# Score products of a batch as one step over four banks of PSUM, with new order lists and another set of whole chunks

## What was changed

A score step now makes all sixteen heads of a batch: for each of the four tiles (c) it makes the four heads (j) one after another, without a wait, each head j in a bank of its own, so that tile c lies in column block c of four adjacent banks. It takes banks 0 to 3 or 4 to 7 at once, waits for both pairs of queries and keys, and signals once. The readers of the scores (B, and M in attention 2) wait for the whole step and read with a stride across four banks. PSUM is one tensor of eight banks. The lists of all engines have another order. The chunks K.1.0 to K.1.3 and O.1.1 become whole; O.2.0, F.0.12 and F.0.3 become split. The number of split chunks made in advance, the bank lags and the order of the loads change too. The lists of ScalarE, VectorE and GpSimd are left out below.

```diff
--- before.py
+++ after.py
@@ -26,76 +26,72 @@
 BIG = 3.4028234663852886e38
 
 PE_ORDER = """
-Z.0.1.0 Z.0.1.1 Z.0.0.0 Z.0.0.1 q.0.1.0 q.0.0.1 q.0.0.2 q.0.1.2 q.0.0.0 K.0.0 K.0.1 q.0.0.3 q.0.1.1 S.0.0.0.0
-q.0.1.3 S.0.0.0.1 K.0.3 K.0.2 S.0.0.0.2 S.0.1.0.0 S.0.0.0.3 S.0.0.1.0 S.0.1.1.0 S.0.1.0.1 S.0.0.1.1 S.0.1.1.1
-S.0.1.0.2 S.0.1.1.2 S.0.0.1.2 S.0.1.1.3 S.0.0.1.3 S.0.1.0.3 V.0.0.3 V.0.0.1 V.0.0.0 V.0.0.2 T.0.0.1 V.0.1.0 K.1.0
-V.0.1.2 T.0.0.0 K.1.2 K.1.1 V.0.1.1 K.2.0 T.0.0.3 A.0.0.1 A.0.0.0 T.0.0.2 V.0.1.3 T.0.1.3 A.0.0.3 A.0.0.2 O.0.0.1
-O.0.0.0 T.0.1.2 T.0.1.1 T.0.1.0 O.0.0.3 O.0.0.2 K.2.1 A.0.1.2 A.0.1.3 K.1.3 Z.1.0.1 A.0.1.0 Z.1.0.0 A.0.1.1 O.0.1.3
-O.0.1.2 O.0.1.1 O.0.1.0 q.1.0.1 q.1.0.2 q.1.0.3 q.1.0.0 Z.1.1.1 Z.1.1.0 S.1.0.1.0 S.1.0.0.0 S.1.0.1.1 S.1.0.0.1
-S.1.0.1.2 S.1.0.0.2 S.1.0.1.3 S.1.0.0.3 V.1.0.0 q.1.1.3 V.1.0.3 q.1.1.1 V.1.0.1 V.1.0.2 q.1.1.0 q.1.1.2 T.1.0.2
-S.1.1.0.0 S.1.1.1.0 S.1.1.0.1 S.1.1.1.1 S.1.1.0.2 S.1.1.1.2 S.1.1.0.3 S.1.1.1.3 V.1.1.3 T.1.0.3 V.2.0.1 V.1.1.1
-V.2.0.2 V.1.1.0 T.1.0.0 A.1.0.3 T.1.0.1 A.1.0.2 V.1.1.2 V.2.0.3 T.1.1.1 T.1.1.3 A.1.0.0 A.1.0.1 O.1.0.3 O.1.0.0
-O.1.0.2 T.1.1.2 T.1.1.0 A.1.1.1 O.1.0.1 A.1.1.3 A.1.1.2 A.1.1.0 V.2.0.0 O.1.1.2 O.1.1.0 O.1.1.3 O.1.1.1 Z.2.0.0
...
+Z.0.1.0 Z.0.0.0 Z.0.0.1 Z.0.1.1 q.0.0.3 q.0.0.0 q.0.0.2 q.0.0.1 K.0.2 K.0.0 K.0.1 K.0.3 q.0.1.3 S.0.0 V.0.0.3
+q.0.1.1 q.0.1.0 q.0.1.2 V.0.0.1 V.0.0.2 V.0.0.0 S.0.1 V.0.1.3 V.0.1.1 T.0.0.0 V.0.1.2 K.1.1 K.1.0 T.0.0.3 V.0.1.0
+K.1.3 T.0.0.2 T.0.0.1 A.0.0.0 A.0.0.3 A.0.0.2 A.0.0.1 T.0.1.1 T.0.1.2 T.0.1.0 O.0.0.3 O.0.0.2 O.0.0.0 O.0.0.1
+T.0.1.3 A.0.1.1 A.0.1.0 A.0.1.2 A.0.1.3 K.1.2 O.0.1.1 Z.1.0.1 O.0.1.3 Z.1.0.0 O.0.1.2 O.0.1.0 q.1.0.2 q.1.0.0
+q.1.0.1 q.1.0.3 Z.1.1.0 Z.1.1.1 S.1.0 q.1.1.0 V.1.0.3 V.1.0.2 q.1.1.1 q.1.1.3 V.1.0.1 q.1.1.2 V.1.0.0 S.1.1 T.1.0.0
+T.1.0.3 V.1.1.3 V.1.1.0 K.2.2 V.1.1.2 T.1.0.1 V.1.1.1 T.1.0.2 A.1.0.0 A.1.0.1 A.1.0.3 A.1.0.2 O.1.0.1 O.1.0.0
+T.1.1.3 O.1.0.2 O.1.0.3 T.1.1.2 T.1.1.1 T.1.1.0 A.1.1.3 A.1.1.2 A.1.1.1 A.1.1.0 O.1.1.2 O.1.1.1 Z.2.0.1 Z.2.0.0
+O.1.1.3 O.1.1.0 K.2.1 h.0.0.0 h.0.0.3 Z.2.1.0 Z.2.1.1 h.0.0.1 h.0.1.2 h.0.1.0 h.0.1.3 H.0.11 H.0.9 H.0.7 H.0.5
+F.0.0.3 F.0.0.0 H.0.8 F.0.1.3 F.0.1.11 h.0.1.1 F.0.1.0 H.0.6 F.0.0.9 F.0.0.11 H.0.4 H.0.13 F.0.1.9 F.0.0.8 H.0.10
...
+V.2.0.0 S.2.1 T.2.0.1 T.2.0.0 V.2.0.1 V.2.0.2 V.2.1.2 V.2.0.3 V.2.1.0 V.2.1.1 V.2.1.3 T.2.0.2 T.2.1.2 T.2.0.3
...
 """
...
 WHOLE = """
-F.0.12 F.0.3 H.0.0 H.0.1 H.0.2 H.0.3 H.1.0 H.1.1 H.1.2 H.1.3 O.0.0 O.0.1 O.1.0 O.1.2 O.1.3 O.2.0 O.2.2 O.2.3 Q.0.0
-Q.0.1 Q.0.2 Q.0.3 Q.1.0 Q.1.1 Q.1.2 Q.1.3 Q.2.0 Q.2.1 Q.2.2 Q.2.3
+H.0.0 H.0.1 H.0.2 H.0.3 H.1.0 H.1.1 H.1.2 H.1.3 K.1.0 K.1.1 K.1.2 K.1.3 O.0.0 O.0.1 O.1.0 O.1.1 O.1.2 O.1.3 O.2.2
+O.2.3 Q.0.0 Q.0.1 Q.0.2 Q.0.3 Q.1.0 Q.1.1 Q.1.2 Q.1.3 Q.2.0 Q.2.1 Q.2.2 Q.2.3
 """
 RAW_SLOTS = 14
 SPLIT_SLOTS = 14
@@ -103,10 +99,10 @@
 H_SLOTS = 6
 PROBS = 6
 PT_SLOTS = 3
-SPLIT_LEAD = 6
-BANK_LAG = {'S': 5, 'T': 1, 'G': 2}
-SP_FIRST = 'x0 enc0 w0 w1 w2 w3 w4 w5 enc1 w6 masks w7 w8 w9'
-SP_LATER = {21: 'row4', 29: 'row0', 31: 'row3', 40: 'row1', 60: 'row2'}
+SPLIT_LEAD = 7
+BANK_LAG = {'S': 3, 'T': 0, 'G': 11}
+SP_FIRST = 'x0 w0 w1 w2 w3 w4 w5 enc0 w6 w7 w8 w9 masks enc1'
+SP_LATER = {12: 'row2', 23: 'row0', 39: 'row1', 59: 'row4', 82: 'row3'}
 
 
 ORDERS = {"pe": PE_ORDER.split(), "act": ACT_ORDER.split(), "dve": DVE_ORDER.split(), "pool": POOL_ORDER.split()}
@@ -186,14 +182,6 @@
 W_SLOT, W_BEFORE = slots_of(SPLIT_ORDER, lambda c: LAST_AT[c], SPLIT_SLOTS)
 
 
-def fills_of(step):
-
-    if kind_of(step) == "S":
-        g, b, pair, _ = numbers(step)
-        return [name("S", g, b, 2 * pair + i) for i in range(2)]
-    return [fill_of(step)]
-
-
 def fill_of(step):
     kind, n = kind_of(step), numbers(step)
     if kind in ("K", "Q"):
@@ -202,7 +190,7 @@
         return name(kind, n[0], n[1], n[2] // 2)
     if kind in ("V", "O", "F"):
         return name({"F": "G"}.get(kind, kind), n[0], n[1])
-    if kind == "T":
+    if kind in ("S", "T"):
         return step
     if kind == "A":
         return name("A", n[0], n[1], n[2] // 2)
@@ -219,22 +207,43 @@
           "H": "GE"}
 FILLS, FILL_END = [], {}
 for _k, _s in enumerate(ORDERS["pe"]):
-    for _f in fills_of(_s):
+    _f = fill_of(_s)
+    if _f is not None:
         if _f not in FILL_END:
             FILLS.append(_f)
         FILL_END[_f] = _k
-BANK, BANK_BEFORE = slots_of(FILLS, lambda f: FILL_END[f] + BANK_LAG.get(kind_of(f), 0), 8)
+
+
+def banks_of(fills):
+
+    held = [(-1, None)] * 8
+    first, before = {}, {}
+    for fill in fills:
+        left = (FILL_END[fill] + BANK_LAG.get(kind_of(fill), 0), fill)
+        if kind_of(fill) == "S":
+            half = min((0, 4), key=lambda h: max(held[h:h + 4])[0])
+            took = range(half, half + 4)
+        else:
+            took = [min(range(8), key=lambda j: held[j][0])]
+        first[fill] = took[0]
+        before[fill] = sorted({held[j][1] for j in took} - {None})
+        for j in took:
+            held[j] = left
+    return first, before
+
+
+BANK, BANK_BEFORE = banks_of(FILLS)
 FIRST_OF_FILL = {}
 for _s in ORDERS["pe"]:
-    for _f in fills_of(_s):
-        FIRST_OF_FILL.setdefault(_f, _s)
-
-
-def reader_of(fill):
+    FIRST_OF_FILL.setdefault(fill_of(_s), _s)
+
+
+def readers_of(fill):
     if kind_of(fill) == "S":
 
-        return name("B" if numbers(fill)[0] < 2 else "M", *numbers(fill))
-    return name(READER[kind_of(fill)], *numbers(fill))
+        tiles = [name("B" if numbers(fill)[0] < 2 else "M", *numbers(fill), c) for c in range(KC)]
+        return [max(tiles, key=lambda t: AT["dve"][t])]
+    return [name(READER[kind_of(fill)], *numbers(fill))]
 
 
 def of_kind(engine, *kinds):
@@ -315,7 +324,7 @@
         sums = sb("sums", [P, len(TILES), HJ])
         rsum = sb("rsum", [P, len(TILES), HJ])
 
-        banks = [ctx.enter_context(nc.psum_tensor(f"bank{i}", [P, 512], F32)) for i in range(8)]
+        banks = ctx.enter_context(nc.psum_tensor("banks", [P, 8, 512], F32))
 
         w_loaded = [sem(f"w_loaded{i}") for i in range(RAW_SLOTS)]
         x_loaded = [sem(f"x_loaded{b}") for b in range(NB)]
@@ -351,7 +360,7 @@
             return cols[:, COL[vector] + c:COL[vector] + c + 1]
 
         def bank(fill):
-            return banks[BANK[fill]]
+            return banks[:, BANK[fill], :]
 
         def loads_before(chunk):
             return sum(RAW_SLOT[c] == RAW_SLOT[chunk] for c in CHUNKS[:CHUNK_INDEX[chunk] + 1])
@@ -420,9 +429,10 @@
         @blk.tensor
         def _(pe):
             def take_bank(step):
-                for fill in fills_of(step):
-                    if FIRST_OF_FILL[fill] == step and BANK_BEFORE[fill] is not None:
-                        pe.wait_ge(*did(reader_of(BANK_BEFORE[fill])))
+                if FIRST_OF_FILL[fill_of(step)] == step:
+                    for fill in BANK_BEFORE[fill_of(step)]:
+                        for reader in readers_of(fill):
+                            pe.wait_ge(*did(reader))
 
             def await_weights(chunk):
                 if chunk in WHOLE_CHUNKS:
@@ -543,20 +553,17 @@
 
             def scores(step):
 
-                g, b, pair, r = numbers(step)
+                g, b = numbers(step)
                 take_bank(step)
-                if r == 0:
+                for pair in range(2):
                     queries = name("Eq", g, b, pair)
                     pe.wait_ge(*did(queries if queries in ENGINE_OF else name("EQ", g, pair)))
                     pe.wait_ge(*did(name("EK", g, pair)))
-                else:
-                    pe.wait_ge(*did(name("S", g, b, pair, r - 1)))
-                for i in range(2):
-                    c = 2 * pair + i
-                    j = (r + c) % HJ
-                    part = slice(j * HD, (j + 1) * HD)
-                    last = nc.tensor.matmul(bank(name("S", g, b, c))[:, batch(j)], q[part, c, batch(b)],
-                                            k[part, g % 2, c, batch(b)], start=True, stop=True)
+                for c in range(KC):
+                    for j in range(HJ):
+                        part = slice(j * HD, (j + 1) * HD)
+                        last = nc.tensor.matmul(banks[:, BANK[step] + j, block(c)], q[part, c, batch(b)],
+                                                k[part, g % 2, c, batch(b)], start=True, stop=True)
                 last.then_inc(signal(step), 1)
 
             def turn(step):
@@ -610,7 +617,7 @@
                 pieces = [name(kind, *n[:-1], 2 * pair + i) for i in range(2)]
                 act.wait_ge(*did(last_of(pieces)))
                 if kind == "K" and g == 2:
-                    act.wait_ge(*did(last_of([name("S", 0, b, pair, HJ - 1) for b in range(NB)])))
+                    act.wait_ge(*did(last_of([name("S", 0, b) for b in range(NB)])))
                 at, width = (batch(n[1]), S) if kind == "q" else (slice(0, TOK), TOK)
                 for i in range(2):
                     c = 2 * pair + i
@@ -797,7 +804,7 @@
```

(46 more changed lines are left out.)

29 lines of the change are left out of this document (23 added, 6 removed).

## What the kernel has to compute

```python
# layer 0
ln = layernorm(x);  q, k, v = split(ln @ w_qkv + b_qkv)
x = x + merge(attention(q, k, v, mask_1x1xSxS2)) @ w_ao + b_ao
ln = layernorm(x);  q = ln @ w_q + b_q;  k, v = split(ctx @ w_kv + b_kv)
x = x + merge(attention(q, k, v, mask_Bx1xSxS2)) @ w_co + b_co
x = x + gelu(layernorm(x) @ w1 + b1) @ w2 + b2
# layer 1
q = layernorm(x) @ q_w + q_b;  k = ctx @ k_w + k_b;  v = ctx @ v_w + v_b
x = x + merge(softmax(where(keys, q k^T * scale, min)) v) @ cproj_w + cproj_b
x = x + gelu(layernorm(x) @ fc_w + fc_b) @ proj_w + proj_b
# attention(q, k, v, mask) of layer 0
scores = q k^T / sqrt(32);  scores = scores * mask - 10000 * (1 - mask)
softmax(scores) v
```

## The kernel as it stood

| | |
|---|---|
| time, median of 3 runs | 242.38 us (241.65 to 244.93) |
| the profiled execution's own time | 242.18 us |
| its span on the slowest core (core 4) | 240.1 us |
| spans of the 8 cores | 233.6 to 240.1 us |
| PE busy | 220.6 us |
| DVE busy | 165.7 us |
| ACT busy | 136.5 us |
| mean granted TensorE clock, core 4 | 0.978 |
| DMA, mean over the span | 137 GB/s |

### One profiled run, no edit

One profiled execution on the slowest core, in us unless ns is written; L12 is line 12 of the kernel. 1 busy time (PEld: TensorE's weight loads), 2 busy tenths in 40 slices (PEclk: granted clock), 3 DMA queues, 4 the chain that ended last, 5 costly groups with the idle time before them and its releaser, 6 DMA issues.

```text
span 240.1 us, 4820 instructions; the slowest of 8 cores (233.6 to 240.1 us)
## 1 busy us (share of the span) xinstructions
PE 220.6 (92%) x1588; PEld 184.3 (77%) x1588; DVE 165.7 (69%) x479; ACT 136.5 (57%) x399; POOL 58.0 (24%) x57
## 2 busy tenths in 40 slices
...
DMA packets 18599, 32.83 MB, mean 137 GB/s; under 512 B 2320, under 2 KB 3088, under 8 KB 18576
## 3 DMA queue, kind: packets, MB, share of 16 engines
...
## 4 chain that ended last, share of the span: by engine, by line
PE 71%; DMA 9%; ACT 8%; DVE 6%; issue 3%; SPq 1%; DVEq 0%; ACTq 0%
PE bank L463 11%; PE bank L480 9%; PE bank L481 8%; PE bank L482 8%; PE bank L477 7%; DMA w_raw<-in_weights 7%; PE bank L467 5%; PE bank L469 5%; PE bank L471 5%; PE bank L568 5%; DVE w_lo L791 3%; PE bank L558 3%; PE bank L580 3%; ACT probs L635 2%; PE bank L490 2%
## 5 line engine op out<-in xcount | busy, mean ns | idle before, releaser
L791 DVE TENSOR_TENSOR w_lo<-w_raw,w_hi 128x512 fp32r<-128x512 f32 x67 | 53.3, 821 | 15.0 <-ACT w_hi L603 15.0
L603 ACT ACTIVATE w_hi<-w_raw 128x512 fp32r<-128x512 f32 x82 | 48.9, 627 | 22.9 <-DMA w_raw<-in_weights 19.5
L463 PE MATMUL bank<-src,w_raw 128*128 128x128 f32 x320 | 40.9, 284 | 1.7 <-issue 1.4
L463 PEld LDWEIGHTS bank<-src,w_raw 128*128 128x128 f32 x320 | 39.2, 198 | 4.2 <-DVE src L772 1.7
L635 ACT ACTIVATE probs<-probs,mn 128x128 f32<-128x128 f32 x96 | 37.2, 394 | 3.7 <-DVE mn L842 3.7
L965 POOL TENSOR_TENSOR w_lo<-w_raw,w_hi 128x512 fp32r<-128x512 f32 x15 | 21.9, 1466 | 36.0 <-ACT w_hi L603 36.0
L480 PE MATMUL bank<-w_hi,h_hi 128*128 128x512 f32 x60 | 25.1, 419 | 1.0 <-ACT h_raw L699 0.6
L699 ACT ACTIVATE h_raw<-bank,cols 128x256 f32<-128x256 f32 x32 | 14.4, 468 | 17.4 <-PE bank L471 14.9
L481 PE MATMUL bank<-w_lo,h_hi 128*128 128x512 f32 x60 | 23.7, 395 | 0.0
L482 PE MATMUL bank<-w_hi,h_lo 128*128 128x512 f32 x60 | 23.7, 394 | 0.0
L467 PE MATMUL bank<-src_hi,w_hi 128*128 128x256 f32 x112 | 19.2, 295 | 1.9 <-ACT h_raw L699 1.8
...
## 6 DMA issues: line engine op xcount, KB each, us to landing
w_raw<-in_weights SPq DMA_DIRECT2D x112, 256.0 KB, 4.5
...
```

What stands on the lines that cost most here:

```text
L463: last = nc.tensor.matmul(dst, w[:, block(c)], whole[:, c, at], start=(c == 0), stop=(c == KC - 1))
L603: nc.scalar.activation(w_hi[:, W_SLOT[chunk], :], w_raw[:, RAW_SLOT[chunk], :], ACT.Copy)\
L791: nc.vector.tensor_tensor(w_lo[:, W_SLOT[chunk], :], w_raw[:, RAW_SLOT[chunk], :], w_hi[:, W_SLOT[chunk], :].bitcast(F32), ALU.subtract).t ...
```

## A guess before measuring

TensorE was taken to set the pace, busy 220.6 of 240.1 us. Score products 2.5, whole chunks -0.4 and new lists 2 summed to a gain of 4.1 us: 238.3 us predicted, range 232 to 245.

## On the chip

The kernel now needs 4.0% less time.

The changed kernel takes 233.22 us (median of 4 runs, 232.54 to 234.07) where the kernel before takes 242.95 us (median of 4 runs): a ratio of 0.960, with a 95% interval of 0.951 to 0.969. Measured again later, beside the last experiment, the ratio was 0.955 (0.945 to 0.964). The forecast was 238.3 us, a gain of 4 us; the measured one is 9.7 us.

What follows compares the result with a forecast made beforehand.

Steps and rivals of the forecast that it cites:

- The mechanism of the rate: Score products on TensorE: without semaphore waits between a pair's four steps, records near the context product's 36 ns, from about 70.
- the size of the rate's gain: 192 score records on TensorE: from about 13.4 us to 9.6 us at 50 ns each, a gain of 3.8 us.
- The discount: Second attention, a third of the score gain: counted as nothing because other work sets its chain, leaving 2.5 us.
- a guess of 2 us of gain: New lists: V.2.0 leaves the second attention and loads shift, 2 us gained, though it could fall the other way.
- 0.4 us of loss: Whole-chunk exchange: adds about 0.4 us to TensorE, but takes two splits off ScalarE and VectorE.
- The case for slower: Score steps: TensorE stands some 1 us per six batches, emptied second attention adds 3 us: about 247 us, chance 0.16.

Runs made afterwards that it cites:

- the last experiment: Changed kernel with heads sent two by two, each pair of tiles' next two waiting for its last two, as in the old score step: 238.56 us, ratio 0.981.

## Review

### Why the time fell by more than was forecast

**The main cause.** The score products run faster on TensorE, and inside the attentions the time that they give back arrives in full. Their 192 records took 16.0 us before and 7.0 us after. With everything new but heads sent two by two behind semaphore waits, as before, the kernel took 238.56 us; without those waits it took 232.55 us on the same chip, and the kernel before 244.6 us there (ratios of 0.981 and 0.955). So the pace alone is 6.0 of 12.0 us, for 5.9 us of records (in the mean of the eight cores' spans 4.9 of 9.2 us). The other half came with the new order, chunks and bank plan; 3.1 us fewer score records are among it, and its parts were not separated.

**The mechanism of the rate was right.** It was said that the waits among the small steps slowed the score products, and that the context product's rate of 36 ns a record was the best to hope for. The score step came to 37 ns a record, 1.17 us for 32. Both parts of it count: with no waits but only two row groups (and two banks) in turn, the step took 1.72 us; with the old waits in the old lists 2.50 us, and in the new lists 2.21 us. Whether it is the four row groups or the four banks was not separated, since each row group has its own bank. The Trainium skill ("TensorEngine Tiling (Array Packing)", "Gotcha 1: PSUM Pressure") says that different row tiles can't use one bank of PSUM at the same time and that software has to see to it. The old layout, one bank for the four heads of a tile, is of the kind that needs such an order; a bank for each head does not. No run here let two row groups write one bank without a wait, so that sentence itself is not shown.

**The step that failed was the size of the rate's gain: 3.8 us was forecast, 9.0 us measured.** The whole gain was 9.7 us where 4.1 us was forecast, and this term is most of the difference. Two errors made it, of 2.6 us each. First, the old cost was taken as 13.4 us, 70 ns a record as read from two long pieces of the first attention, where the group's own row says 16.0 us, 83 ns a record: a batch's 32 records in the second attention took 2.50 to 2.79 us, 78 to 87 ns each, and the pieces of four scattered through the third took 0.49 us, 122 ns each. Second, 50 ns (9.6 us in all) was taken for the new rate, since each head loads 128 columns of weights where the context product loads 32; measured were 37 ns and 7.0 us. The longer loads cost nothing that shows: the 192 loads last 181 to 187 ns each in the trace and the records still follow at 37 ns, so several loads are under way at once.

**The discount failed too.** A third of the gain was written off, since in the second attention the chain of the kernel before ran over a transfer and over ScalarE and VectorE. With only the pace changed, in the new lists, the second attention became 2.1 us shorter for 2.1 us less of score records, on every core: in full. The new lists kept TensorE busy there (its busy share was 8.8 of 9 us at 61 to 70 us and 6 of 6 behind), so the wait that was read in the old chain was not one of the new kernel.

**The clock was left out.** In the kernel before, three of the eight cores fell to the lower clock in the first attention, at some 32 to 35 us, and four in the second, at some 80 to 83 us, behind slow score steps and waits; in the changed kernel none did there. The mean granted clock rose from 0.992 to 0.999, which at a span of 238 us is about 1.7 us of TensorE's time (0.007 times 238, an estimate from these two numbers). On the four cores that fell in the second attention it took 40.5 us in the mean, on the other four 38.7 us. With the waits put back one pair behind the other (137 ns a record) the clock came down to 0.955 and the kernel to 260.85 us, 25.4 us more of mean span than the changed kernel, each taken against the kernel before on its chip, for 18.8 us more of records: there slow score products cost twice, themselves and the clock behind them. With heads two by two behind waits in the new order, the kernel of 238.56 us, the clock was 0.999, so this part of the gain came with the rest of the change, not with the last 5.9 us of records. Why only some cores fell, with the same steps on all, is open.

**The lists and whole chunks: a guess of 2 us of gain and 0.4 us of loss; measured, 4.3 us of gain in mean span.** That is what the kernel of 238.56 us, with everything new but the pace, gained over the kernel before. The 0.4 us was itself low: at the forecast's 0.3 us a chunk, two more whole chunks make 0.6 us. Of the 4.3 us, 3.1 us fewer score records (12.9 instead of 16.0 us, since each batch's eight small steps became one run) and the clock's 1.7 us are candidates and come to 4.8 us together; neither was run by itself. The four key chunks made whole, alone in the kernel before, gave a ratio of 0.990 (0.980 to 0.9995), 1.5 us of mean span from three of ten executions, too little to tell a gain from none. The lists also moved work: the second attention is 5.2 us shorter at the old pace, but 2.8 us of that are values of the third attention that are now made there, and the MLP behind it is 2.7 us longer with two key chunks that are new in it.

**The case for slower was real, but not in the new lists.** It was that TensorE would stand for four banks and both pairs of queries. In the changed kernel the score steps waited 1.6 us in all. With the new step put into the old lists, both batches' steps in a row and the old bank lags, TensorE waited 3.2 us for queries and 6.6 us for a bank held by scores, the clock fell to 0.956, and the kernel took 263.17 us, 7% more than before. So the rate is the cause that was shown, for half of the gain, and here it was collected with an order that spreads the two steps; whether a smaller repair of the old order would do is not shown.
